# Two of the second half's experts, and its routing logits, computed in the first turn of an eight-head recurrent layer

## Chip, cores and metric

One Trainium2 chip, eight cores. Each core computes one of the eight batch entries on its own; nothing is exchanged between cores. The metric is device microseconds of the slowest core, lower is better. Engines are named as the profile names them: PE (TensorE matmul), ACT (ScalarE), DVE (VectorE), POOL (GpSimd), SP (the DMA queues).

## The reference, cut

Two layers follow each other on `x` of 1024 tokens by 128 channels per core. The first is a small recurrence with an FP4 feed-forward gate. The second is what this text is about:

```python
xn = layernorm(x)
# attention: 8 heads, gated delta rule over 1024 tokens
q, k, v = short_conv(xn @ Wq.T), short_conv(xn @ Wk.T), short_conv(xn @ Wv.T)
g = -exp(A_log) * softplus(xn @ Wfa.T @ Wfb.T + dt_bias); beta = sigmoid(xn @ Wb.T)
S = S * exp(g_t); delta = b_t * (v_t - k_t S); S = S + k_t delta; o_t = q_t S
s = (rmsnorm(o) * o_norm_w * sigmoid(gate)) @ Wo.T
# feed-forward: 4 experts, the one with the largest logit is taken per token
idx = argmax(xn @ Wg + bg)
y = gelu(xn @ W1[e] + b1[e]) @ W2[e] + b2[e]      # for e in 0..3
out = x + s * silu(y[idx])
```

The kernel computes all four experts for every token and picks one by comparing logits.

## The kernel before

Channels lie on the 128 partitions, tokens along the free dimension, all in fp32. The attention works head by head ("items" 0 to 7). For one item each engine has a list of named steps, written out by hand in tables, and runs strictly in that order. Semaphores hold a step back until its inputs are there, and everything behind it on the same engine waits too.

- `P` (Pa, Pk, Pq, Pv): projections into the two banks `wide`; ACT copies them out (L740 to L760, the copies of k, q and v are L760), DVE adds three taps of the short convolution to each of k, q and v (`T01` to `T23`, L951). The next projection may not overwrite `wide` before those three are done. `Pg` is the gate's projection.
- `Ba`, `Ue`, `Ul`, `E`, `F`: the decay. `H`: a logarithm and an exponential on 8 columns (L803, L805).
- `L0` to `L6`, `X1` to `X6`, `G0` to `G6`, `Y0` to `Y5`: the triangular inverse inside each chunk of 128 tokens, in seven levels over PE, ACT, DVE and POOL. `G6` on ACT (L789) is its end, `Ka` and `Kb` turn k.
- `C0r`, `C0d`, `C0s` to `C7s`: the recurrence over eight chunks, a chain in which PE, DVE or ACT, and PE again follow each other, since each needs the last one's result (rt L1054, dl L846, st L1059 and L1061).
- `O`, `N`, `R`, `W`: outputs, their norm, and the output projection.

A turn of the steady loop (`TURN`) runs the inverse of item i, the recurrence of item i-1 (steps with `-`) and the projections of item i+1 (steps with `+`). Ahead of the loop `FILL` does the first item's projections; the first turn is `TURN` for item 0 without the `-` steps; `LAST` holds item 7's inverse and recurrence with the end of item 6.

The feed-forward is spread into the places where the attention leaves room. It runs in two halves of 512 tokens. For each half and expert there are four units: `u` (PE, W1 times xn, two passes of 128x512), `v` (ACT, gelu, L701), `d` (PE, W2 times it, adding up over four units); then `w` (ACT, adds the bias and leaves the bank, L708), `l` and `m` (PE and ACT, one expert's logits, L715), and on DVE the comparing of logits and the choosing (`s` steps). Half 0 (units 0 to 15) is in `FILL`, half 1 (units 16 to 31, `l4` to `l7`) wholly in `LAST`. Half 0's weights lie in the tiles `kst`, `vs` and `q2`, which the attention then uses, so for half 1 the SP queue loads the weights again into `at`, `ar`, `cq`, `aw` and `sumt` (L374 to L380) while item 6's recurrence runs. `h` and `e` steps load ACT's function tables by hand (silu, and logarithm with exponential), others are put in by the compiler where a function needs one. `j` and `H0b` and the like are matmuls whose result nobody reads.

## Time and profile before

| | us |
|---|---|
| median of 2 runs | 596.49 (595.29 and 597.69) |
| profiled execution | 594.91 |
| its span, slowest core (core 7) | 593.1 |
| spans of the eight cores | 586.9, 586.8, 586.9, 592.2, 589.7, 586.9, 591.9, 593.1 |
| PE, DVE, ACT, POOL busy on core 7 | 521.4, 405.6, 373.4, 295.9 |

The span runs from the first to the last instruction of a core. The profiled execution's own time is 1.8 us more than the span of its slowest core. Up to about 80 us the first layer runs, then FILL to about 133.5, the first turn to 181.1, six steady turns to 491.1, and the last turn. Each page row names an engine's line of the kernel, what it writes and reads, how many there are, their busy time and mean, and the idle time of the engine ahead of them with what ended it. "PEclk" is the TensorE clock granted, as a share of full speed.

### The profile page before, as it was taken

The page shows a single profiled execution, that of the slowest core. Times are in us where ns is not written, and L with a number is a line of the kernel's source. Part 1 is how long each engine was busy: PE and PEld are TensorE (multiplying, and loading weights), DVE is VectorE, ACT ScalarE, POOL GpSimd, SP SyncE. Part 2 cuts the span into 40 slices and gives each one's busy share as a digit, 9 for nine tenths or more (in the row PEclk, how much of TensorE's full clock was granted, in tenths as well). Part 3 has the DMA queues.
Part 4 walks back from the last instruction along what each step waited for, and adds up shares of the span by engine and source line. Part 5 has one row for each costly group of instructions (what it writes and reads, how often), then busy time and mean ns, then how long its engine had stood idle before and what let it go on. Part 6 is the DMA issues. An engine that isn't in the chain of part 4 may idle for free.

```text
span 593.1 us, 21911 instructions; the slowest of 8 cores (586.8 to 593.1 us)
## 1 busy us (share of the span) xinstructions
PE 521.4 (88%) x9535; PEld 340.0 (57%) x9535; DVE 405.6 (68%) x676; ACT 373.4 (63%) x637; POOL 295.9 (50%) x331
## 2 busy tenths in 40 slices
PE   0787769968798899899999989999998997999996
PEld 0343433425476676566567666766765775866553
DVE  6989815585787888768778876868887685324116
ACT  3236868855557775775777577567757754347554
POOL 0000020049748767748766784877677486632000
PEclk9998979997789999999899999989999999579999
DMA  8900000000000000000000000000000002200000
GB/s 233 304 3 2 0 1 1 0 2 3 4 3 2 4 4 2 3 2 4 3 3 3 3 3 4 2 2 4 4 4 2 4 3 77 88 2 1 2 0 37
DMA packets 5376, 12.30 MB, mean 21 GB/s; under 512 B 480, under 2 KB 2592, under 8 KB 4896
## 3 DMA queue, kind: packets, MB, share of 16 engines
q1 hardware_dynamic: 5280, 10.89, 5.9%
q8 instruction: 76, 1.25, 0.9%
q14 instruction: 20, 0.16, 0.1%
HBM read 10.37 MB, written 0.52 MB: 18 GB/s over the span
## 4 chain that ended last, share of the span: by engine, by line
PE 57%; DVE 12%; ACT 8%; issue 7%; POOL 2%; DVEq 0%; SPq 0%; ACTq 0%; POOLq 0%
PE bank L398 42%; PE wide L398 13%; DVE ks L951 2%; DVE aw L934 1%; DVE al L937 1%; ACT aw L816 1%; DVE st L1061 1%; ACT at L808 1%; ACT at L740 1%; PE bank L403 1%; DVE sumt L973 1%; DVE gm L1021 1%; DVE small L976 1%; POOL kq L1144 1%; ACT L701 1%
## 5 line engine op out<-in xcount | busy, mean ns | idle before, releaser
L1144 POOL TENSOR_TENSOR kq<-kq,dec 128x512 f32<-128x512 f32 x96 | 113.9, 1187 | 60.8 <-PE bank L398 58.6
L398 PE MATMUL wide<-xn,packs 128*128 128x512 f32 x128 | 69.4, 669 | 4.0 <-SPq L109 2.9
L398 PE MATMUL bank<-kq,ks 128*32 128x32 f32 (+2 forms) x2944 | 66.3, 210 | 3.9 <-POOL ks L1147 3.6
L398 PEld LDWEIGHTS bank<-kq,ks 128*32 128x32 f32 (+1 forms) x2944 | 54.8, 120 | 21.6 <-issue 8.6
L1147 POOL TENSOR_TENSOR ks<-ks,dec 128x256 f32<-128x256 f32 x96 | 65.0, 677 | 0.0
L846 ACT ACTIVATE dl<-bank 128x128 f32<-128x128 f32 x64 | 17.8, 278 | 66.2 <-PE bank L398 66.1
L1144 POOL TENSOR_TENSOR kq<-kq,al 128x512 f32<-128x512 f32 x16 | 24.6, 1539 | 57.9 <-PE bank L398 57.9
L1061 DVE SCALAR_TENSOR_TENSOR st<-st,etot,bank 128x128 f32<-128x128 f32 x48 | 16.4, 341 | 45.0 <-PE bank L398 45.0
L398 PEld LDWEIGHTS bank<-gm,akk 32*32 32x32 f32 (+1 forms) x2432 | 37.4, 113 | 15.3 <-issue 7.6
L398 PE MATMUL bank<-gm,akk 32*32 32x16 f32 (+2 forms) x2432 | 42.7, 189 | 0.4 <-issue 0.3
L398 PEld LDWEIGHTS bank<-xb,gmc 32*32 32x32 f32 (+1 forms) x2304 | 29.2, 111 | 19.1 <-issue 10.1
L1132 POOL TENSOR_TENSOR o<-o,q 128x512 f32<-128x512 f32 x14 | 19.9, 1422 | 39.1 <-ACT o L854 39.1
L398 PEld LDWEIGHTS wide<-xn,packs 128*128 128x128 f32 x128 | 24.5, 211 | 24.7 <-issue 19.0
L1054 DVE TENSOR_TENSOR rt<-vs,bank 128x128 f32<-128x128 f32 x56 | 16.0, 286 | 31.0 <-PE bank L398 31.0
L398 PE MATMUL bank<-st,kq 128*128 128x128 f32 x112 | 27.4, 328 | 10.8 <-DVE st L1061 9.2
L951 DVE SCALAR_TENSOR_TENSOR cq<-wide,packs,cq 128x1023 f32<-128x1023 f32 (+2 forms) x24 | 30.4, 1267 | 8.3 <-ACT cq L760 8.0
L398 PE MATMUL bank<-xb,gmc 32*32 32x16 f32 (+1 forms) x2304 | 33.4, 187 | 2.3 <-ACT xb L782 1.1
L951 DVE SCALAR_TENSOR_TENSOR cv<-wide,packs,cv 128x1023 f32<-128x1023 f32 (+2 forms) x24 | 30.7, 1277 | 4.4 <-ACT cv L760 4.3
L1104 POOL MEMSET akk<- 128x1024 f32 x1 | 1.0, 951 | 64.6 <-POOLq L1232 64.6
L398 PEld LDWEIGHTS bank<-st,kq 128*128 128x128 f32 x112 | 18.6, 197 | 23.3 <-DVE st L1061 18.2
L951 DVE SCALAR_TENSOR_TENSOR ks<-wide,packs,ks 128x1023 f32<-128x1023 f32 (+2 forms) x24 | 30.6, 1275 | 1.1 <-ACT ks L760 0.9
L1021 DVE COPY_PREDICATED gm<-masks,bank 128x256 f32<-128x256 uint32 x40 | 19.6, 489 | 17.0 <-PE bank L398 16.8
(275 smaller groups left out, 1301.5 us busy)
## 6 DMA issues: line engine op xcount, KB each, us to landing
packs<-in_packs SPq DMA_DIRECT2D x1, 2104.0 KB, 17.0
z_wab<-in_wab SPq DMA_DIRECT2D x1, 1152.0 KB, 10.5
kst<-in_w SPq DMA_DIRECT2D x1, 1024.0 KB, 14.3
vs<-in_w SPq DMA_DIRECT2D x1, 1024.0 KB, 15.5
z_x_tok<-in_x SPq DMA_DIRECT2D x2, 256.0 KB, 5.7
z_x_chan<-in_x_t SPq DMA_DIRECT2D x1, 512.0 KB, 9.3
at<-in_w SPq DMA_DIRECT2D x1, 512.0 KB, 3.9
cq<-in_w SPq DMA_DIRECT2D x1, 512.0 KB, 3.5
```

Source lines behind the costliest of these rows:

```text
L398: return nc.tensor.matmul(out, lhsT, rhs, start=start, stop=stop, **tile)
L403: last = nc.tensor.transpose(chunk(out, g), chunk(src, 4 * half + g), ident)
L701: A((hid_late if late(n) else e_hid)[n % 4], bank[:], ACT.Gelu, bias=e_b1[:, e * F1 + f:e * F1 + f + 1]).then_inc(e_gelu, 1)
L740: A(at[:], wide[:], ACT.Abs, bias=z).then_inc(absz, 1)
L846: A(dl[:, c, :], b_c[:, 0:P], ACT.Copy).then_inc(dcopy, 1)
L951: V.scalar_tensor_tensor(dst, src, w, dst, ALU.mult, ALU.add).then_inc(conv, 1)
L1021: V.copy_predicated(in_chunks(first(gm[:], l), l), mask(by_row, l), in_chunks(packed(b_back[:, 0:256], l), l)).then_inc(gset, 1)
L1054: V.tensor_tensor(rt[:], chunk(vs[:, p, :], c), b_c[:, 0:P], ALU.subtract).then_inc(rsub, 1)
L1061: V.scalar_tensor_tensor(st[:, c + 1, :], st[:, c, :], etot[:, c:c + 1], b_c[:, 0:P], ALU.mult, ALU.add).then_inc(snew, 1)
L1132: G.tensor_tensor(o2[:, cols(half)], o2[:, cols(half)], q2[:, p, cols(half)], ALU.add).then_inc(oq2, 1)
L1144: G.tensor_tensor(x, x, ahead[:, part].unsqueeze(1).unsqueeze(3).to_broadcast([P, 2, n // 2, h]), ALU.mult).then_inc(lup, 1)
L1147: G.tensor_tensor(x, x, each(behind[:, part], h), ALU.mult).then_inc(lup, 1)
```

## The change

Units 16 to 23 and the four logit products of half 1 move from `LAST` to a new table `FIRST`, which replaces `TURN` for item 0. Experts 2 and 3 come first in half 1, experts 0 and 1 stay in `LAST` (`ORDER`). The weights get tiles of their own, so the second load of them and the waits on it are gone. The choice between experts 2 and 3 is made in the first turn; two masks are kept in a new tile `keep` until the end. `LAST` is in a new order throughout. The table `FILL` is written twice in the new file, and the second one holds: it is the old order but for POOL's `x` (two memsets), which moves to the end of `FIRST`, and for the names of DVE's two `s` steps. `TURN` is the same.

```diff
+ORDER = tuple((0, n) for n in range(E1)) + ((1, 2), (1, 3), (1, 0), (1, 1))
+FILL_UNITS, FIRST_UNITS = E1 * F1, (E1 + 2) * F1
+NARROW_UNITS = FIRST_UNITS + F1
...
+FIRST = {
+    "pe": """Va l4 +Pa L1a Vb l5 H0b L1b +Pk l6 l7 X1 L2a L2b u16 H1c G1 X2 L3a u17 d16 L3b u18 +Pq u19 d17 G2 X3 L4a
...
+    "act": """Sv H Va m4 e3 +Ba +Ue m5 +Ul m6 L1 Vb m7 +Pk X1 L2 +F v16 v17 v18 h6 +Pq X2 L3 +Sk v19 v20 X3 w4 +Z v21
...
-    "pool": """L0a L0b J x""".split(),
+    "pool": """L0a L0b J""".split(),
...
+        keep = sb("keep", [P, T])
-        w1_late, w2_late, wg_late = (at, ar), (cq, aw), sumt
+        mid_hid = [half_of(x[:, 1, :], n) for x in (kst, vs) for n in range(2)]
+        kept = [half_of(keep[:], n).bitcast(U32) for n in range(2)]
+        up_bank = lambda n: (b_ups[n % 3] if n < FILL_UNITS or n >= NARROW_UNITS else b_o[0] if n < FIRST_UNITS else b_x[0])
+        b_down = (b_g[1], b_o[0], b_g[1], b_o[0], b_o[1], b_o[1], b_x[1], b_g[1])
...
-            steps(0, 0, before=False)
+            for s in FIRST[engine]:
+                if s[0] == "+":
+                    step(s[1:], 1, 1)
+                else:
+                    step(s, 0, 0)
...
-            for n in range(2):
-                sp.wait_ge(dcopy, upto(dcopy, ITEMS - 2, 3 * n + 1))
-                sp.dma_start(w1_late[n].rearrange("p (e k) -> p e k", k=F1 * P),
-                             e["w1_in"][:, 2 * n:2 * n + 2]).then_inc(late_in, 16)
...
                 if s == "u":
+                    (g, e), f = ORDER[n // F1], n % F1
+                    if n == FILL_UNITS:
+                        pe.wait_ge(e_log, 2 * E1)
+                    after(pe, e_gelu, n if FILL_UNITS <= n < NARROW_UNITS else n - 2)
+                    mm(up_bank(n)[:], chunk(e_w1[:, e], f), xn[:, cols(g)]).then_inc(e_up, 1)
...
                 if s == "z" and n == 0:
-                    pe.wait_ge(late_in, 80)
                     pe.wait_ge(stat, upto(stat, ITEMS - 1))
...
                     pe.wait_ge(vsd, upto(vsd, i))
+                    if i == 0:
+                        pe.wait_ge(e_out, E1 + 2)
...
+            def choose_upper():
+                dve.wait_ge(e_sel, CHOICES + 5)
+                dve.wait_ge(e_out, E1 + 2)
+                V.copy_predicated(e_y[4], e_above[1], e_y[5]).then_inc(e_sel, 1)
+            def choose_lower():
+                dve.wait_ge(e_sel, CHOICES + 6)
+                dve.wait_ge(e_out, E1 + 4)
+                V.copy_predicated(e_y[6], kept[0], e_y[7]).then_inc(e_sel, 1)
+                dve.wait_ge(e_sel, CHOICES + 7)
+                V.copy_predicated(e_y[4], kept[1], e_y[6]).then_inc(e_sel, 1)
...
                 if s == "x":
-                    pool.wait_ge(e_sel, CHOICES)
+                    pool.wait_ge(e_sel, CHOICES + 6)
...
-        e = dict(q2=q2, kst=kst, vs=vs, w1=kst[:].rearrange("p two (a f) -> p (two a) f", f=F1 * P),
+        e = dict(w1=sb("e_w1", [P, E1, F1 * P])[:], w2=sb("e_w2", [P, E1, F1, P])[:], wg=sb("e_wg", [P, E1, P])[:],
```

Below are rows of the compiled programs, each the line, the operation, what it writes and reads, the shape, and how often it stands in a row. `wide<-xn,packs` is a projection; a product of `xn` with `e_w1` is a `u`, with `e_wg` an `l`, one that reads `e_w2` a `d`; `gm,akk` is an `X` step, `xb,gmc` a `G`, `kq,ks` an `L`.

PE before, the start of the first turn, from `M4` on:

```order
L398 MATMUL wide<-gam,square 128x8
L398 MATMUL bank3<-kq,ks 32x2x16 x32
L398 MATMUL wide<-xn,packs 128x512 x2
L403 MATMUL bank7<-square,cv 128x128 x4
L398 MATMUL bank4<-xn,square 128x256
L398 MATMUL bank4<-gm,akk 32x16 x32
L398 MATMUL bank2<-kq,ks 32x2x16 x16
L398 MATMUL wide<-xn,packs 128x512 x2
L398 MATMUL bank5<-xb,gmc 32x16 x32
```

PE after, the same place:

```order
L406 MATMUL wide<-gam,square 128x8
L411 MATMUL bank7<-square,cv 128x128 x4
L406 MATMUL bank6<-xn,e_wg 128x512
L406 MATMUL wide<-xn,packs 128x512 x2
L406 MATMUL bank3<-kq,ks 32x2x16 x16
L411 MATMUL bank7<-square,cv 128x128 x4
L406 MATMUL bank6<-xn,e_wg 128x512
L406 MATMUL bank4<-xn,square 128x256
L406 MATMUL bank3<-kq,ks 32x2x16 x16
L406 MATMUL wide<-xn,packs 128x512 x2
L406 MATMUL bank6<-xn,e_wg 128x512 x2
L406 MATMUL bank4<-gm,akk 32x16 x32
```

`Va` and a logit product now stand ahead of the next item's first projection, and three more logit products around its second.

ACT before, from the copies of `Ba` (`at`, `ar`) to the copy of the q projection:

```order
L814 ACTIVATE al<-at 128x1024
L816 ACTIVATE aw<-at 128x1024
L782 ACTIVATE xb<-bank4 128x256
L803 ACTIVATE small<-small 128x8
L805 ACTIVATE small<-small 128x8
L760 ACTIVATE ks<-wide,packs 128x1024
L798 ACTIVATE vs<-bank7,small 128x128 x4
L770 ACTIVATE akk<-bank2 128x64x4
L819 ACTIVATE al<-al,packs 128x1024
L735 ACT_TABLE_LOAD
L770 ACTIVATE akk<-bank3 128x32x8
L822 ACTIVATE ks<-ks 128x1024
```

ACT after, from the exponential's end to the q projection's copy (the line of gelu is L709, that of the logits L722):

```order
L722 ACTIVATE o2<-bank6,e_vec 128x512
L765 ACTIVATE ks<-wide,packs 128x1024
L787 ACTIVATE xb<-bank4 128x256
L775 ACTIVATE akk<-bank2 128x64x4
L824 ACTIVATE al<-al,packs 128x1024
L709 ACT_TABLE_LOAD
L709 ACTIVATE kst<-bank6,e_vec 128x512 x2
L709 ACTIVATE vs<-bank6,e_vec 128x512
L740 ACT_TABLE_LOAD
L765 ACTIVATE cq<-wide,packs 128x1024
L787 ACTIVATE xb<-bank4 128x256
L775 ACTIVATE akk<-bank3 128x32x8
```

Three gelus and two table loads now stand ahead of the copy of q. In the whole first turn there are nine table loads where there were four.

PE before, the beginning of item 7's recurrence, from `C0d` (`bank6<-vs,gmt`):

```order
L398 MATMUL bank6<-vs,gmt 128x128
L398 MATMUL wide<-cv,cq 128x512
L398 MATMUL bank6<-dl,kst 128x128
L398 MATMUL wide<-xn,at 128x512
L398 MATMUL bank6<-st,kq 128x128
L398 MATMUL bank2<-xn,ar 128x512
L398 MATMUL bank6<-rt,gmt 128x128
L398 MATMUL wide<-xn,sumt 128x512
```

PE after, a little later in the same recurrence:

```order
L406 MATMUL wide<-al,e_w2 128x512
L406 MATMUL bank6<-rt,gmt 128x128
L406 MATMUL bank6<-dl,kst 128x128
L406 MATMUL bank5<-cv,e_w2 128x512
L406 MATMUL bank6<-st,kq 128x128
L406 MATMUL bank4<-xn,e_w1 128x512
```

Before, each step of the recurrence has a matmul of the feed-forward behind it, in places two; after, there are places with none (`rt,gmt` and `dl,kst` stand side by side).

## Rows read from the trace of the kernel before

**Rows 1.** Spans and mean granted clock of two cores.

```profile
core 5: 586.9 us, clock 0.965
core 7: 593.1 us, clock 0.951
```

**Rows 2.** Stretches of core 7: length, busy time and count by engine, PEclk, DMA share, GB/s.

```profile
133.50:181.10 47.60, 40.42 (x1103) 27.77 (x1103) 34.54 (x45) 26.99 (x44) 34.85 (x40) 0.79 0.01 3
181.10:232.70 51.60, 47.91 (x1151) 33.90 (x1151) 41.02 (x68) 35.34 (x62) 37.66 (x41) 1.00 0.01 3
491.10:520.80 29.70, 26.49 (x733) 21.12 (x733) 11.59 (x29) 12.22 (x29) 20.95 (x26) 0.73 0.27 82
520.80:552.40 31.60, 31.54 (x353) 19.59 (x350) 9.81 (x19) 21.29 (x33) 7.03 (x10) 0.93 0.01 2
552.40:580.10 27.70, 27.70 (x108) 15.64 (x107) 6.21 (x18) 14.22 (x26) 0.00 (x0) 1.00 0.00 1
580.10:593.10 13.00, 8.53 (x33) 4.31 (x31) 8.52 (x13) 5.33 (x9) 0.00 (x0) 1.00 0.11 41
```

**Rows 3.** Stretches of core 5 in its last turn, up to item 7's C0d.

```profile
490.80:516.50 25.70, 22.16 (x732) 17.15 (x733) 11.59 (x29) 12.13 (x29) 20.45 (x26) 0.93 0.32 95
516.50:546.10 29.60, 29.55 (x355) 18.61 (x349) 9.82 (x19) 21.25 (x33) 7.49 (x10) 1.00 0.01 2
```

**Rows 4.** Timeline of PE in item 7's recurrence: start, duration, work, idle before.

```profile
554.76 1.02 PE L398 MATMUL bank<-xn,ar 128*128 128x512 f32 x2
555.62 0.38 PE L398 MATMUL bank<-rt,gmt 128*128 128x128 f32 x2
555.85 1.02 PE L398 MATMUL wide<-xn,sumt 128*128 128x512 f32 x2
```

**Rows 5.** Timeline of PE where no feed-forward work lies in the recurrence.

```profile
493.96 0.49 PE L398 MATMUL bank<-rt,gmt 128*128 128x128 f32 x2
494.82 0.49 PE L398 MATMUL bank<-dl,kst 128*128 128x128 f32 x2 [0.37 <-ACT dl L846]
...
495.75 0.49 PE L398 MATMUL bank<-st,kq 128*128 128x128 f32 x2
496.61 0.49 PE L398 MATMUL bank<-rt,gmt 128*128 128x128 f32 x2 [0.38 <-DVE rt L1054]
```

**Rows 6.** Timeline of ACT in the first turn, four of its rows.

```profile
138.95 1.11 ACT L740 ACTIVATE at<-wide,packs 128x1024 f32<-128x1024 f32 x1 [3.33 <-PE wide L398]
...
144.56 1.10 ACT L760 ACTIVATE ks<-wide,packs 128x1024 f32<-128x1024 f32 x1
...
157.25 1.11 ACT L760 ACTIVATE cq<-wide,packs 128x1024 f32<-128x1024 f32 x1 [1.18 <-PE wide L398]
...
180.31 0.59 ACT L789 ACTIVATE gmt<-bank 64x512 f32<-64x512 f32 x1 [0.39 <-PE bank L398]
```

**Rows 7.** Timeline of DVE in the first turn: taps of k, last tap of v, M3.

```profile
149.79 3.88 DVE L951 SCALAR_TENSOR_TENSOR ks<-wide,packs,ks 128x1023 f32<-128x1023 f32 x3
...
170.28 1.27 DVE L951 SCALAR_TENSOR_TENSOR cv<-wide,packs,cv 128x1021 f32<-128x1021 f32 x1
...
176.71 0.72 DVE L973 STREAM_TRANSPOSE sumt<-wide 128x512 f32<-128x512 f32 x1 [1.65 <-PE wide L398]
```

**Rows 8.** Timeline of DVE, the last of five comparing operations of one half.

```profile
581.42 0.69 DVE L897 TENSOR_TENSOR kst<-aqk,q 128x512 uint32<-128x512 f32 x1
```

**Rows 9.** Groups by line: the gelu of a unit (its first 16).

```profile
L701 ACT ACTIVATE kq<-bank,e_vec 128x512 f32<-128x512 f32 x16 | 10.6, 690 | 4.5 <-PE bank L398 4.5
```

**Rows 10.** Timeline of ACT in the last turn: table loads ahead of L803 and L805.

```profile
498.22 1.28 ACT L803 ACT_TABLE_LOAD   x1
...
499.74 1.28 ACT L805 ACT_TABLE_LOAD   x1
```

**Rows 11.** Timeline of PE in the first turn: item 1's first projection, item 0's C0d.

```profile
135.07 3.78 PE L398 MATMUL wide<-xn,packs 128*128 128x512 f32 x4
...
181.10 0.46 PE L398 MATMUL bank<-vs,gmt 128*128 128x128 f32 x2
```

More of the change, by code:

```diff
@@ new lines @@
+    "act": """-C0d Sv e3 L1 -C1d +Ba +Ue -C2d +Ul X1 -C3d H +Pk Va -C4d L2 +F h4 -C5d L3 +Sk X2 Vb -C6d +Pq L4 -C7d +Z
+        X3 Pg -Oa +Sq e5 -Ob +Pv L5 X4 +Q L6a L6b -Na X5 -Nb h6 X6 Ka Kb G6""".split(),
+    "dve": """-C0s -C1r G0 Y0 L0 -C1s -C2r L1 -C2s -C3r +E -C3s G1 -C4r +T01 -C4s +T02 -C5r +T03 L2 Y1 -C5s -C6r L3
+        -C6s G2 -C7r +T11 Y2 +T12 +T13 L4 +D G3 +Sq Y3 +T21 L5 +T22 G4 +T23 Y4 L6a L6b +Dq -Ra -Rb G5 -Wa Y5 -Wb
+        +M3 Eg +M4 Eq""".split(),
+    "pool": """L1a L1b L2a L2b L3a L3b L4a L4b L5a -Oa -Ob L5b L6a L6b +L0a +L0b +J""".split(),
+}
@@ L225, in l1_attention @@
         b_c, b_m = b_o = bank[6:8]
-        q2, kst, vs = e["q2"], e["kst"], e["vs"]
+        q2, kst, vs = (sb(n, [2, T]) for n in ("q2", "kst", "vs"))
         half_of = lambda ap, n: ap[:, n * HALF:(n + 1) * HALF]
@@ new lines, in l1_attention @@
+        hid_late = [half_of(x[:], n) for x in (cv, al) for n in range(2)]
+        late_y = [half_of(ks[:, 0, :], n) for n in range(2)]
+        e_y = [y_out[:, 0:HALF], half_of(st[:].rearrange("p c v -> p (c v)"), 0),
+               half_of(st[:].rearrange("p c v -> p (c v)"), 1), half_of(dl[:].rearrange("p c v -> p (c v)"), 0),
+               y_out[:, HALF:T], half_of(dl[:].rearrange("p c v -> p (c v)"), 1), late_y[0], late_y[1]]
+        e_logit = [half_of(x[:], n) for x in (osb, o2) for n in range(2)]
@@ L324, in l1_attention, with steps @@
         out_sent = sem("out_sent", 0)
-        late = lambda n: n >= EARLY_UNITS
         def turns(engine, step):
-            def steps(i, p, before=True, behind=True):
+            def steps(i, p):
                 for s in TURN[engine]:
                     if s[0] == "-":
-                        if before:
-                            step(s[1:], i - 1, 1 - p)
+                        step(s[1:], i - 1, 1 - p)
                     elif s[0] == "+":
-                        if behind:
-                            step(s[1:], i + 1, 1 - p)
+                        step(s[1:], i + 1, 1 - p)
                     else:
@@ L461, in last_item @@
                 if s[0] == "S":
-                    pe.wait_ge(e_gelu, NARROW_UNITS + 6 + half)
+                    pe.wait_ge(e_gelu, UNITS - 2 + half)
                     pe.wait_ge(sqr, upto(sqr, i))
@@ L885, in compare @@
             def compare(g):
-                l, above = (logit_late, above_late) if g else (e_logit, e_above)
+                l = e_logit
                 done = CHOICES * g
```

187 lines of the change are left out of this document (85 added, 102 removed).

## The prediction

> **What bounds the kernel now.** First the spans by core: most cores end near core 5's 586.9 us, core 7 at 593.1 sets the time [rows 1]. Then the stretches. In a steady turn PE is busy 47.9 of 51.6 us at a granted clock of 1.00 [rows 2]: that turn is PE's, and the change leaves it alone. The first turn takes 47.6 us with PE busy 40.4, but at a clock of 0.79, so a good part of that busy time is slowness, not work, and no other engine is near full (DVE 34.5, POOL 34.9, ACT 27.0) [rows 2]. There a chain sets the pace: projection into `wide`, copy by ACT, three taps on DVE, next projection. The last turn has three parts. Item 6's recurrence, 491.1 to 520.8, runs at a clock of 0.73 on core 7 and takes 29.7 us; core 5 does it in 25.7 at 0.93 [rows 2, 3]. The end of item 7's inverse (29.6 us on core 5, PE busy 29.55) and item 7's recurrence (27.7 us, PE busy all of it) are PE's alone [rows 2, 3]. The end, 13.0 us, is a chain of norm, product and output.
>
> **The unit moved.** A `u`, `d` or `l` is two passes of 128x512. From one start to the next matmul's start it holds PE 0.86 us (554.76 to 555.62), a recurrence matmul 0.23 (555.62 to 555.85) [rows 4]. 8 `u`, 8 `d` and 4 `l` move: 20 x 0.86 = 17.2 us of PE work leaves the last turn and enters the first.
>
> **Item 7's recurrence.** From C0d to C7d lie 21 links. Before, 23 feed-forward matmuls lie in them: 23 x 0.86 = 19.8, 21 x 0.22 = 4.6, and 3.3 for Oa and two products of the norm: 27.7, the row. After, 13 remain, but five links have nothing in them, and a bare link doesn't take 0.22: from `rt` to `dl` it is 0.86 (493.96 to 494.82), from `st` to `rt` 0.86 (495.75 to 496.61), since ACT or DVE lies between [rows 5]. So 13 x 0.86 + 4.6 + 3.3 + 5 x (0.86 - 0.22) = 22.3, a gain of 5.4. Of ten matmuls taken out a third comes back as waiting.
>
> **After C7d.** One unit (0.86) and a quarter us of what lies with it stood between C7d and Ob; both are now ahead of C7d: gain 1.1. The comparing leaves DVE there, five operations of 0.69 [rows 8], but the last `rb` was not what ended the run, so that is worth nothing.
>
> **End of item 7's inverse.** Of 12 feed-forward matmuls in this part two stay: 10 x 0.86 = 8.6 us less PE work. Both halves of L5 and Vb move in from the part ahead, about 1.7. That leaves 22.7 of core 5's 29.6. It will not be reached: the matmuls covered waits. By following the new order I find these uncovered: `Pg` for ACT's copy of Vb 1.3, X4 and X5 for DVE's part of G3 and G4 0.6 and 0.7, `Ka` and `Kb` for DVE's sum of item 6 some 1.0, X6 and G6 about 0.9. So about 27.2, a gain of 2.4.
>
> **Item 6's recurrence.** One unit is in it now. POOL's chain gets L2 earlier, X3 and L5 no longer stand in front of the recurrence. H and its two table loads stay in ACT's way, now ahead of L1 instead of behind X1. I take 3.0, from nothing to 4.5. The second load of the weights, DMA share 0.27 [rows 2], is over long before `z0` waits for it and costs nothing before or after.
>
> Last turn together: 5.4 + 1.1 + 2.4 + 3.0 = 11.9 us less, 9 to 15.
>
> **First turn.** I follow the new order from M4 at 133.5, which doesn't move.
> 1. Va and l4 stand ahead of item 1's first projection. At the half clock of that place (1.2 of 2.4 GHz; four passes of the projection take 3.78 [rows 11], twice 1.88) they cost 1.6: its copy on ACT starts at 140.4 instead of 138.95 [rows 6].
> 2. Between it and the copy of k ACT now does m5, m6, m7 (about 0.69 each, like a gelu [rows 9]), L1 and Vb: the copy of k starts at about 149.1 instead of 144.56 [rows 6].
> 3. DVE ends the taps of k at 157.7, not 153.7 [rows 7]. Behind them stand five comparing operations, 3.4 us [rows 8], which ACT's next steps cover.
> 4. Three gelus (2.1) and two table loads (1.28 each [rows 10]) stand ahead of the copy of q, and each of these `u` waits for the gelu before it, as they share one bank: copy of q at about 160 instead of 157.25 [rows 6], v's projection 4.5 later.
> 5. `Sq` and v23 each want another table and stand between two taps of v for DVE: the last tap ends at about 181.7 instead of 171.55 [rows 7]. Here most is lost.
> 6. M3 then starts at about 186 instead of 176.7 [rows 7], the copy of G6 on ACT at 190.4 instead of 180.3 [rows 6], and in the new order Ka and Kb stand behind it and behind a table load: C0d about 193.6 instead of 181.1 [rows 11].
>
> That is 12.5 later. The walk takes every wait in series, and POOL's chain for item 1 moves by less (about 9), so that the next turn can give a little back: I take 11. From below the cost is bounded by PE: its work from item 1's first projection to G6 is 28.3 us at full clock plus 17.2, begun at 136.7: it can't be through ahead of 183, 3 us later than now. From above by the clock: a stretch of 20 us at half clock on the fuller PE adds up to 8, so 19 with the 11. POOL's `x` (two memsets of 0.95) moves behind item 1's J and is covered by POOL's waits for PE in the turn behind, where it is busy 37.7 of 51.6 us [rows 2].
>
> At one place the Trainium skill bears on this. The row shows a load ahead of L803 and another ahead of L805 [rows 10], and the new first turn has the same pair. ScalarE: Activation LUTs, on table sets, has a logarithm followed by an exponential at one load, as one set holds both. By that rule the first turn would be 1.3 us shorter, and the sum with it; the rows decide for two loads.
>
> **Sum.** 594.9 + 11 - 11.9 = 594.0 for the profiled execution. The median of the runs stands 1.6 above it (596.5), so 595.6, rounded to 595.5. What a measurement of this kernel can tell from no change is about 2%, 12 us; this is no change.
>
> **Rivals.**
> - *The first turn takes the work nearly free* (0.17). For: PE's clock there is 0.79 and idle gaps are many; fuller work could hold the clock up, and the cost falls to PE's bound of 3. Against: the table loads and the gelus on ACT don't depend on PE's clock. 594.9 + 3 - 11.9 + 1.6 = 587.6, and 584.5 if the last turn gives its 15.
> - *Slower: the half clock in a full first turn* (0.13). Before, half clock there fell in part on time in which PE waited anyway. Now the u-v-d steps are on the path. A half-clock stretch of 20 us on them costs 8: 603.5, and 606 if also the last turn gives only 9. It decides if the clock in the first turn stays under about 0.75. For: 0.79 now. Against: PE has 17 us more of wide matmuls, which leave less idle time.
> - *The last turn falls to half clock* (0.07). With the matmuls gone PE idles between recurrence steps, and item 6's recurrence, which has such bare steps, ran at 0.73 [rows 2]. Then the 19.1 us of work (22.3 less the five waits) double in about half of the part: 10 us more, 605.5. Against: steady turns hold 1.00. The Trainium skill names this mechanism (TensorE: Matmul & The Clock Gate, what's actually happening): an idle PE drops to the lower clock; by that rule alone the gain of the recurrence is lost.
> - *Forecast*: cost and gain near each other (0.63).
>
> **Numbers.** 595.5; low 585 takes in the free first turn with most of the last turn's best, high 606 the half clocks. Faster by over 2% (under 584.6) takes the whole first rival and more: 0.10. Slower by over 2% (over 608.4) needs two of the bad cases: 0.09. Same 0.81.
>
> **What would show it.** Item 0's C0d at about 192 on core 7, with DVE's last v tap near 181; if it is under 186 the first turn was cheaper than I say. The recurrence of item 7 in 22 to 23 us, with idle time of about 0.4 before bare `dl` and `rt` matmuls. X4 to C0d of item 7 in about 17.5. Steady turns at 51.6. I'm wrong if steady turns change, if the last turn gains under 8 or over 16, or if the first turn grows by under 5 or over 17.

## The result, and the profile after

The changed kernel took 614.1 us (median of 11 runs, 610.3 to 646.4) where the kernel before, run beside it, took 597.1 (median of 10): a ratio of 1.028, 95% interval 1.026 to 1.031. It is slower; the prediction was 595.5 us. The profiled execution took 611.1 us. (In some executions of any of these kernels the cores of one die show a lower clock all through and take some 20 to 30 us more; ratios leave those out, the cores compared below are undisturbed ones, and where a kernel has too few such executions only its cores are compared.)

Spans by core of the changed kernel, to be held against [rows 1]:

```profile
core 4: 600.2 us, clock 0.966
core 5: 609.0 us, clock 0.958
core 6: 609.4 us, clock 0.961
core 7: 609.1 us, clock 0.958
```

Stretches of core 7, in the columns of [rows 2]: first turn, the turn behind it, item 6's recurrence, the end of item 7's inverse, item 7's recurrence, the end:

```profile
133.90:200.80 66.90, 55.61 (x1141) 32.82 (x1141) 40.49 (x53) 41.01 (x62) 39.59 (x43) 0.92 0.01 2
200.80:253.70 52.90, 49.76 (x1150) 34.64 (x1150) 39.71 (x64) 35.33 (x62) 34.31 (x38) 0.97 0.01 3
512.80:542.70 29.90, 23.48 (x634) 17.91 (x634) 11.08 (x29) 12.78 (x26) 18.58 (x23) 0.80 0.01 3
542.70:574.40 31.70, 26.65 (x435) 18.92 (x429) 8.90 (x17) 16.08 (x29) 9.24 (x12) 0.87 0.01 2
574.40:596.90 22.50, 20.63 (x88) 12.24 (x86) 6.07 (x18) 8.20 (x16) 0.00 (x0) 1.00 0.01 1
596.90:609.10 12.20, 7.78 (x30) 4.19 (x30) 6.00 (x9) 7.06 (x10) 0.00 (x0) 1.00 0.11 43
```

Against [rows 2], on core 7: first turn 66.9 for 47.6, +19.3 (medians over the cores: 66.5 for 50.1); the last turn's four parts +0.2, +0.1, -5.2 and -0.8, together -5.7; the six turns between, 312.0 for 310.0, +2.0; M4 0.4 later. That is the 16.0 us between 609.1 and 593.1. So the first turn cost 8 us more than the 11 I gave it, and the last turn gave 6 less than the 11.9. Both are outside what the prediction allowed (5 to 17, and 8 to 16).

Two readings of the first turn before the experiments. PE is busy 15 us more and idle 11.3 instead of 7.2: the moved work did not go into the idle places, it brought its own. And its clock is 0.92, not 0.79. The timeline of ACT on core 7 (start, duration, work, idle before) shows where the walk of the prediction left the run:

```profile
157.93 1.28 ACT L740 ACT_TABLE_LOAD   x1
159.23 1.11 ACT L765 ACTIVATE cq<-wide,packs 128x1024 f32<-128x1024 f32 x1
...
169.54 0.69 ACT L709 ACTIVATE kst<-bank,e_vec 128x512 f32<-128x512 f32 x1 [5.70 <-PE bank L406]
...
173.84 1.11 ACT L765 ACTIVATE cv<-wide,packs 128x1024 f32<-128x1024 f32 x1 [0.42 <-PE wide L406]
...
182.93 0.38 ACT L787 ACTIVATE xb<-bank 128x256 f32<-128x256 f32 x1
...
197.55 0.59 ACT L794 ACTIVATE gmt<-bank 64x512 f32<-64x512 f32 x1 [0.59 <-PE bank L406]
198.16 1.28 ACT L740 ACT_TABLE_LOAD   x1
```

And DVE's, the steps between the taps of v:

```profile
175.93 0.43 DVE L1043 COPY_PREDICATED gm<-masks,bank 128x256 f32<-128x256 uint32 x1 [8.63 <-PE bank L406]
...
179.65 1.27 DVE L973 SCALAR_TENSOR_TENSOR cv<-wide,packs,cv 128x1022 f32<-128x1022 f32 x1
...
185.79 0.43 DVE L1043 COPY_PREDICATED gm<-masks,bank 128x256 f32<-128x256 uint32 x1 [2.88 <-PE bank L406]
...
187.09 1.24 DVE L973 SCALAR_TENSOR_TENSOR cv<-wide,packs,cv 128x1021 f32<-128x1021 f32 x1
```

The copy of q starts at 159.2 (predicted: about 160). The copy of v is at 173.8, 3 later than the walk had it. The last tap ends at 188.3, predicted 181.7: it waits behind G4, and G4 behind two things. One is the copy of X4 at 182.9, whose matmuls PE ended at 177.2 and which stood in ACT's queue behind v23. The other is d20 to d22, which stand ahead of G4 (`xb,gmc`) in PE's queue:

```profile
182.10 2.12 PE L406 MATMUL bank<-kst,e_w 128*128 128x512 f32 x4
184.06 1.02 PE L406 MATMUL bank<-vs,e_w 128*128 128x512 f32 x2
185.01 0.72 PE L406 MATMUL bank<-xb,gmc 32*32 32x16 f32 x64
```

From there the 7 us stay: G6's copy 197.6 for 190.4, C0d 200.8 for 193.6.

### The profile page after: what moved, and what is told of

The parts are those of the page before. It is cut to its first block, busy times and chain, and to the rows that moved or that the text cites. A ratio compares the mean times of both kernels' runs of the same rounds, so it can differ in the third digit from the quotient of the medians.

```text
span 609.4 us, 21906 instructions; the slowest of 8 cores (600.2 to 609.4 us)
## 1 busy us (share of the span) xinstructions
PE 524.0 (86%) x9533; PEld 338.5 (56%) x9533; DVE 406.2 (67%) x676; ACT 379.1 (62%) x642; POOL 296.8 (49%) x331
## 4 chain that ended last, share of the span: by engine, by line
PE 61%; DVE 10%; issue 8%; ACT 8%; DVEq 0%; SPq 0%; ACTq 0%
PE bank L406 48%; PE wide L406 11%; PE bank L411 1%; DVE ks L973 1%; ACT aw L821 1%; DVE st L1083 1%; ACT at L745 1%; DVE al L959 1%; DVE aw L956 1%; ACT at L813 1%; DVE gm L1043 1%; DVE sumt L995 1%; DVE small L998 1%; ACT L709 1%; ACT dl L851 1%
## 5 line engine op out<-in xcount | busy, mean ns | idle before, releaser
L406 PE MATMUL wide<-xn,packs 128*128 128x512 f32 x128 | 68.1, 659 | 2.9 <-SPq L111 2.9
L406 PEld LDWEIGHTS bank<-kq,ks 128*32 128x32 f32 (+1 forms) x2944 | 54.6, 118 | 28.3 <-issue 19.3
L1169 POOL TENSOR_TENSOR ks<-ks,dec 128x256 f32<-128x256 f32 x96 | 65.7, 685 | 0.0
L1166 POOL TENSOR_TENSOR kq<-kq,al 128x512 f32<-128x512 f32 x16 | 24.7, 1544 | 53.9 <-PE bank L406 53.8
L1076 DVE TENSOR_TENSOR rt<-vs,bank 128x128 f32<-128x128 f32 x56 | 16.1, 287 | 31.7 <-PE bank L406 31.6
L406 PE MATMUL bank<-dl,kst 128*128 128x128 f32 x112 | 27.4, 326 | 5.2 <-ACT dl L851 4.0
```

What stands on the lines that cost most here:

```text
L406: return nc.tensor.matmul(out, lhsT, rhs, start=start, stop=stop, **tile)
L1076: V.tensor_tensor(rt[:], chunk(vs[:, p, :], c), b_c[:, 0:P], ALU.subtract).then_inc(rsub, 1)
L1166: G.tensor_tensor(x, x, ahead[:, part].unsqueeze(1).unsqueeze(3).to_broadcast([P, 2, n // 2, h]), ALU.mult).then_inc(lup, 1)
L1169: G.tensor_tensor(x, x, each(behind[:, part], h), ALU.mult).then_inc(lup, 1)
```

## The experiments

Each version is named e1 to e18. Ratios are to the kernel before. "The ladder" is the triangular inverse, the steps L, X and G. `f`, `g`, `k`, `q` and `r` in the edits are unread matmuls of the identity with the normalized input, put in to give PE work and nothing else.

### The last turn: is it the order, or PE's clock?

Item 6's recurrence was to gain 3.0 and gained nothing, at a clock of 0.80 with PE idle 6.4 of 29.9 us. Before, cores differed: 29.7 us at 0.73 and 25.7 at 0.93 [rows 2, 3]. First the order (e4): H, with its two table loads, back behind X1.

```diff
-    "act": """-C0d -C1d H L1 X1 -C2d Sv L2 -C3d y0 ...
+    "act": """-C0d L1 -C1d -C2d X1 H Sv L2 -C3d y0 ...
```

> The changed kernel with ACT's H (logarithm and exponential with two table loads, 3.0 us) in the last turn back behind X1 as before, instead of ahead of L1. In the new order PE stands 1.9 us for L1 and then falls to half clock for 20 us on every core. Theory H (this wait starts the half clock): item 6's recurrence falls from 30 us to about 26 and the time by 3 to 5 us. Rival (the half clock comes from the feed-forward matmuls that are missing further on): it falls by 1 us or nothing.

Measured: ratio 1.032 (1.010 to 1.053). The recurrence takes 30.8 to 32.6 us on the eight cores where the changed kernel has 29.9 to 30.8, and on core 7 stands at a clock of 0.71. H was not the cause:

```profile
510.80:543.40 32.60, 25.46 (x635) 19.27 (x635) 11.11 (x29) 12.43 (x26) 18.57 (x23) 0.71 0.01 3
```

Then work for PE where it was idle, wide and nine times (e6):

```diff
-... -C2r X1 ... -C4r L3a -C4d -C4s ... -C6s G2 -C7r X3 ... Vb Pg
+... -C2r f0 f0 X1 ... -C4r f0 f0 L3a -C4d f0 -C4s ... -C6s f25 G2 -C7r f25 X3 ... Vb f25 f25 Pg
+                if s[0] == "f":
+                    pe.wait_ge(e_gelu, int(s[1:]) or FIRST_UNITS)
+                    mm(b_x[0][:], ident, xn[:, 0:HALF])
```

> The changed kernel with nine extra 512-column matmuls (identity by the normalized input, into bank b_x[0], that nobody reads) at the places in item 6's recurrence in the last turn where TensorE was idle for 0.4 to 1.9 us: two before X1, two before L3a, one before the link C4s, one before G2, one before X3, two before Pg. Nothing of the computation is changed. Clock theory (the gaps and narrow work of this recurrence let TensorE fall to 1.2 GHz, which stretches it): the half-clock time between C0d.6 and C7d.6, about 20 us on every core of the changed kernel, shrinks to under 10, the recurrence goes from 29.9-30.8 us to 25.5-28, and the whole is 2 to 5 us faster than the changed kernel (609 to 612 on its 614). Order theory (the recurrence is long for ScalarE's order, X1 and the levels waiting behind H and the other copies): the recurrence stays at 30 or becomes longer by the fillers, 30 to 32, half clock or not. A third: wide work in the idle places does not bring the clock back, half clock stays near 20 us.

Core 0, the same two parts. The first is no shorter, since the `f25` wait for ACT's gelu of u24 (2.5 us) and each costs about 1 us, but the clock rose and the part behind it fell from 31.7 to 28.8:

```profile
509.20:540.00 30.80, 27.54 (x648) 17.44 (x648) 11.45 (x29) 12.61 (x26) 18.58 (x23) 0.89 0.01 3
540.00:568.80 28.80, 25.14 (x445) 17.72 (x434) 8.51 (x16) 16.07 (x29) 9.24 (x12) 1.00 0.01 2
```

Narrower, and without that wait (e11):

```diff
+... -C2r g g g X1 ... -C4r g g g L3a -C4d g -C4s ... -C6s g g G2 -C7r g X3 ... Vb g g Pg
+                if s == "g":
+                    mm(b_inv[:, 256:], ident, xn[:, 0:256])
```

> The changed kernel with eleven unread 256-column matmuls (identity by normalized input, 0.5 us each) where TensorE is idle in item 6's recurrence in the last turn; unlike the nine wide ones tried before, they wait for no gelu. Nothing of the computation is changed. Clock theory: half clock between C0d.6 and C7d.6 falls from 20 us to under 10 on most cores, the recurrence from 30 to 26-28 us, the whole 2 to 4 us under the changed kernel. Order theory: the recurrence stays at 29 to 31 us and the total the same.

```profile
508.50:533.90 25.40, 23.27 (x655) 17.29 (x655) 10.74 (x28) 12.63 (x26) 18.59 (x23) 1.00 0.01 3
533.90:563.10 29.20, 24.62 (x438) 17.60 (x433) 9.19 (x18) 16.10 (x29) 9.24 (x12) 1.00 0.01 2
```

The recurrence takes 25.4 us on all eight cores, the clock is 1.00, the spans are 597.6 to 603.5 us instead of 600.2 to 609.4, and the ratio to before is 1.017 (1.012 to 1.022) where the changed kernel has 1.028. (The edit holds twelve matmuls, one more than the expectation counts.) Matmuls that nobody reads make the kernel some 6 us faster. This shows the cause of 7 us in the last turn: PE at 1.2 GHz, 4.5 us in the recurrence and 2.5 in the part behind it.

The counter-test (e5) takes wide work away from the kernel before: the last turn's u16 to u23, d16 to d23 and l4 to l7 on 8 of their 512 columns (the result of those units is left out).

> The kernel before, with the same 20 matmuls (units 16 to 23 and the four logit products) done on 8 columns where they stand in the last turn; half 1's experts 0 and 1 and its logits are then not computed. It is what their leaving can bring at best with the order of before. If the last turn is PE's alone: 17 us less, 580. By my forecast's reckoning (a third comes back as waits): 12 less, 585. If the chains behind bind already: 8 less or under, 589 or more.

```profile
517.40:547.10 29.70, 27.46 (x359) 21.67 (x349) 10.92 (x19) 20.90 (x33) 8.86 (x11) 0.79 0.01 2
547.10:574.10 27.00, 25.72 (x107) 16.45 (x108) 6.20 (x18) 13.99 (x26) 0.00 (x0) 0.91 0.00 1
```

Ratio 0.998 (0.994 to 1.002): 17 us of PE work gone and nothing gained. Core 7's two parts go from 31.6 and 27.7 us [rows 2] to 29.7 and 27.0, at clocks of 0.79 and 0.91 instead of 0.93 and 1.00. The expectation's last line, 589 or more, gave waiting chains as its reason, but PE waits only 2.2 and 1.3 us in these parts, and the lower clock takes back more than that.

### The first turn: volume, tables, clock or order?

**The fill.** The file has two tables FILL, and the second, which holds, keeps the order of before. With the second taken out (e1):

> The changed kernel without the second table FILL, which overrides the first: so the new order of the fill written in the change is in force (ScalarE starts with gelus and reads Ba later; TensorE puts two more up matmuls ahead of Pk). Nothing of the computation is changed. If the fill as it runs, with the order of before, were what costs the time, this would give back up to the 17 us; by my reading of the two traces the fill ends at the same time in both kernels (M4.0 at 133.5 us) and is no part of the loss, so the new order moves the total by its own merit alone, between -4 and +6 us of the changed kernel, and the first turn behind it stays at 66 to 68 us.

M4 comes at 131.1 to 136.7 us (132.0 to 134.5 in the changed kernel), and the first turn takes 65.7 to 68.6 us (65.9 to 68.4). The fill is no part of the loss.

**Size.** The changed kernel with the 20 moved matmuls on 8 columns (e2); with the gelus of that turn as an identity, so without their table loads (e3); with both small at once (e12, whose edit follows in part):

```diff
-                    mm(up_bank(n)[:], chunk(e_w1[:, e], f), xn[:, cols(g)]).then_inc(e_up, 1)
+                    width = 8 if FILL_UNITS <= n < FIRST_UNITS else HALF
+                    mm(up_bank(n)[:, 0:width], chunk(e_w1[:, e], f), xn[:, cols(g)][:, 0:width]).then_inc(e_up, 1)
...
-                    A(hidden(n), up_bank(n)[:], ACT.Gelu, ...
+                    A(hidden(n)[:, 0:width], up_bank(n)[:, 0:width], ACT.Identity if mid else ACT.Gelu, ...
```

> The changed kernel, with the 20 moved matmuls (8 u, 8 d, 4 l of the first turn) done on 8 columns instead of 512, so that half 1's experts 2 and 3 and its logits are not computed. All waits, gelus, table loads and DVE steps of the first turn stay. Theory W (PE's added 17.2 us are what the first turn pays, because PE is full there): the time falls by 14 to 17 us, from 614 to 597 to 600, the first turn (M4 to item 0's C0d) from about 67 us back to 50 to 53. Theory T (ACT's order and its five more table loads are what it pays): the time falls by less than 7 us and the first turn stays above 60 us.

> The changed kernel with an identity in place of the gelu in units 16 to 23 of the first turn (those experts' values are then wrong), so that four of the nine table loads of the first turn (1.28 us each, 5.1 us) are gone, with nothing else moved. Theory T: each load lies on the path between a projection and its copy, 5 us or more fall away, 609 or less. Theory W: PE is behind anyway, 0 to 2 us fall away, 612 to 614.

> The changed kernel in which the work moved to the first turn has almost no size: its twenty matmuls (eight up, eight down, four logits) stream 8 columns instead of 512, its eight gelus work on 8 columns as an identity, so that no table is loaded for them; w4, w5, m4 to m7 and the comparison s2 stay. The result of experts 2 and 3 of the second half is left out by this. The orders of all engines are those of the change. Volume theory (TensorE's added work of 17 us is simply added to a turn that had no room for it, because its idle places of before are waits of the ladder and not spare time): M4.0 to C0d.0 falls from 66-68 us to 50 to 54. Order theory (the new order of the steps is itself slow): it stays above 60, as in the two kernels that shrank only TensorE's or only ScalarE's part (64 to 70 us). Clock theory: TensorE falls to 1.2 GHz for 20 us or more of it and gives back 5 to 10 us, so 56 to 62.

Ratios 1.030 (1.013 to 1.047) for e2 and 1.026 (1.020 to 1.032) for e12. The first turn of each (matmuls narrow, core 7; without tables, core 4; both, core 7):

```profile
133.50:198.30 64.80, 51.99 (x1140) 38.84 (x1141) 40.31 (x53) 41.01 (x62) 39.52 (x43) 0.70 0.01 3
```

```profile
134.00:200.50 66.50, 55.78 (x1140) 32.49 (x1141) 40.88 (x53) 35.46 (x58) 39.94 (x43) 0.92 0.01 2
```

```profile
131.20:195.70 64.50, 52.49 (x1141) 39.37 (x1141) 39.04 (x53) 32.20 (x58) 39.25 (x43) 0.70 0.01 3
```

The volume theory's 50 to 54 us failed, and so did the tables: 5.5 us of ACT's time gone, and the turn on core 4 takes 66.5 us as it did with them. But the rows say why shrinking shows so little: PE is still busy 52 us, for 55.6, at a clock of 0.70 instead of 0.92. Most of the work that was taken out came back as slowness. Half the width (e15) was to part clock from order, with matmuls ahead of M4 and in the last turn to hold the clock, as below:

> The first of these, with the moved work at half its size: the twenty matmuls on 256 of their 512 columns, the eight gelus as an identity on 256 columns without table loads, in the order of the change. The result of experts 2 and 3 of the second half is left out by this. At 8 columns the turn took 63 to 66 us, with 40 us of it at 1.2 GHz, so clock and order could not be told apart there. Now TensorE keeps enough wide work for its clock. Order theory: M4.0 to C0d.0 stays at 60 to 64 us with less than 10 us at half clock. Volume theory: 8 to 10 us of TensorE work less than the kernel with full units, so 54 to 57 us. Clock theory: under 58 only if the half clock goes below 10 us; if it is 20 us or more, 62 to 66.

Core 5:

```profile
135.20:196.70 61.50, 49.44 (x1140) 34.60 (x1141) 40.95 (x53) 33.74 (x58) 39.64 (x43) 0.86 0.01 3
```

61.1 to 63.8 us on the eight cores, PE idle some 12 of them; ratio 1.011 (1.004 to 1.018). The clock did not hold (0.81 to 0.86, some 17 us at half clock and more), so clock and order are not parted here either. But PE's idle time is the same 11 to 12 us as in the full kernel: it is the part that no size touches.

**Order.** Three orders of the same work: the change's own and two others. The first of these (e7) moves Pq, Pv and the G steps ahead of units, copies X2 ahead of v17 and X4 ahead of v23, and puts the silu load where ACT waits:

```diff
-    X2 L3a u17 d16 L3b u18 +Pq u19 d17 G2 X3 L4a L4b d18 u20 L5a d19 u21 +Pv u22 L5b G3 X4 ... +M4 G6 Ka Kb
+    X2 L3a +Pq u17 d16 L3b u18 d17 G2 X3 L4a u19 +Pv L4b d18 u20 L5a G3 d19 u21 X4 L5b u22 ... Ka Kb +M4 G6
```

> The changed kernel with another order of the first turn alone; the same instructions. TensorE's Pq of item 1 goes ahead of u17 and d16, Pv ahead of d18 and u20, G3, G4 and G5 ahead of units, Ka and Kb ahead of G6; ScalarE copies X2 and X4 ahead of the gelus v17 and v23, Pv ahead of v21, the silu table is loaded while it waits for X6 (not ahead of Ka); VectorE copies L4 ahead of v's taps, and the choice s3 goes behind Eg. Chain theory (the first turn is long because ladder, taps and copies stand in line behind unit steps in fixed orders; TensorE is idle 10.6 of its 67.3 us): M4.0 to C0d.0 becomes 58 to 62 us instead of 66.3 to 68.4, and the whole 6 to 8 us faster than the changed kernel. Volume theory (the added TensorE work of 17 us is the price, whatever the order): 64 to 67 us, the whole the same within 2 us. Clock theory: the wait that goes is given back, since TensorE falls to 1.2 GHz for longer in the same turn (over 15 us).

Ratio 1.028 (1.024 to 1.032), first turn 65.9 to 68.3 us: the 58 to 62 of the chain theory failed. With e6's matmuls in the last turn as well (e8):

> Both edits at once: the other order of the first turn, and the nine unread wide matmuls in the last turn. If the two gains are independent the total is the sum of those of the two kernels measured beside it: by the chain and clock theories 8 to 12 us under the changed kernel, so 602 to 606 where it has 614 and the kernel before has 597; by the volume and order theories nothing. None of the theories expects it under the kernel before, since 17 us of TensorE work stay in the first turn.

Ratio 1.023 (1.019 to 1.027). The first turn stays at 65.9 to 68.2 us; what there is of a gain is the last turn's. Then with the clock held: eight 256-column matmuls ahead of M4 (`k`, into `b_o[0]`) and the last turn of e11, first in the change's order (e13), then in the other (e14).

> The changed kernel with the unread 256-column matmuls in item 6's recurrence of the last turn, as in the run that brought that recurrence to 25.4 us, and eight more ahead of the fill's M4, where TensorE waits 5.3 us and then runs its first 7 us of the first turn at 1.2 GHz. Nothing of the computation is changed. If the first turn's excess over before (some 17 us) is the clock's, the dip behind M4.0 goes and the turn falls from 66-68 to 60 us or less. If it is the order's, the dip goes and the turn is 63 to 66 us, as in the two kernels whose moved work was shrunk to almost nothing. Whole: 596 to 602 us by the span of the slowest core.

> The same, with the other order of the first turn (Pq and Pv earlier, X2 and X4 copied ahead of gelus, G3 to G5 ahead of units, K ahead of G6). Alone that order left the turn at 66 us. If TensorE at 1.2 GHz was what took its gain back, it shows now: 4 us or more under the kernel beside it. If TensorE's volume in order is the limit (56 us busy of 66), within 2 us of it.

Core 7 of both:

```profile
132.10:194.10 62.00, 52.12 (x1140) 31.30 (x1141) 39.68 (x53) 40.86 (x62) 39.16 (x43) 0.97 0.01 3
```

```profile
132.70:197.60 64.90, 54.51 (x1141) 30.89 (x1141) 37.67 (x53) 41.34 (x62) 32.75 (x40) 0.95 0.01 3
```

The other order is no better (e14 has 1.016, 1.011 to 1.022). e13 shows the clock's share: on its six undisturbed cores the turn takes 62.0 to 66.9 us, as the clock in it goes from 0.97 down to 0.87. Last, an order taken from before, units put between (e17):

> The changed kernel with the whole moved work at full size, the clock-keeping matmuls (eight ahead of M4, twelve in the last turn's recurrence), and a first turn written from the order of before: the ladder's steps L1a, L1b, X1 and so on and the convolutions stand where the kernel before has them, and l4 to l7, u16 to u23, d16 to d23 are put between them; ScalarE copies X2 and X4 at once, all of k's and q's steps come ahead of gelus, the comparison s2 stands behind G3, Pg and the K steps stand after the units. Nothing of the computation is changed. In the change's order the ladder started 5.7 us later than before (L1a behind l4 and Pa), the copy of X4 came 5.6 us after its matmuls, and the turn took 62.0 to 66 us even with the clock kept, 61.3 to 63.8 with half the work. Order theory: 54 to 59 us now, the whole 590 to 597 (span of the slowest core 588 to 595), as fast as the kernel before. Volume theory: twenty matmuls and eight gelus cost what they cost in any order, 62 to 66 us. If the half clock comes with the denser narrow work, over 15 us of it, then 60 to 63.

63.8 to 66.4 us, PE idle 11 of them, on core 7 at a clock of 0.97: the order theory's 54 to 59 failed. Three orders, and in each PE idles 9 to 12 us. What differs is where. The groups of PE's instructions in the turn, with the idle time ahead of them behind the second bar, first the changed kernel, then e17, both core 7:

```profile
L406 PE MATMUL bank<-kq,ks 128*32 128x32 f32 (+2 forms) x400 | 9.1, 207 | 5.7 <-issue 3.6 <-DVE aqc L1028 1.6 <-DVE aqk L1019 0.5
L406 PE MATMUL bank<-gm,akk 32*32 32x16 f32 (+2 forms) x304 | 5.1, 186 | 2.8 <-issue 2.3 <-ACT akk L775 0.6
```

```profile
L407 PE MATMUL bank<-xn,e_w 128*128 128x512 f32 x16 | 8.9, 638 | 3.7 <-ACT kst L713 2.7 <-ACT vs L713 0.5 <-ACT o L726 0.4
L407 PE MATMUL bank<-xn,e_wg 128*128 128x512 f32 x8 | 5.3, 756 | 6.0 <-ACT osb L726 4.8 <-ACT o L726 1.2
```

In the change's order 8.5 of 11.3 us stand ahead of the ladder's products. In e17, where the ladder goes first, 9.7 of 11.3 stand ahead of the units' `u` and the logit products, nearly all for ACT's reading of the one before.

**Volume alone.** The run that settled most (e18): the kernel before, with 20 matmuls of a unit's size in its first turn, for which nobody waits. Thirteen (`q`) wait for nobody, the last seven (`r`) only until ACT has read the bank they write.

```diff
-    """L1a -C0d -C0s L1b -C1r +Pa -C1d Va H0b ... X2 -C5d Vb -C5s +Pq ... L5b X4 L6a H4a G4 L6b -Na X5 -Nb G5
+    """L1a -C0d -C0s L1b q -C1r +Pa q -C1d Va H0b q ... X2 q -C5d Vb -C5s +Pq q q ... L5b r X4 r L6a H4a r G4 r L6b -Na X5 r r -Nb r G5
+                    if s == "r":
+                        pe.wait_ge(gact, upto(gact, 0))
+                    mm(b_o[0][:], ident, xn[:, 0:HALF])
```

> The kernel before with twenty extra matmuls of a unit's size (128x512, identity by normalized input, result unread) spread over the first turn, and nothing else: no gelu, no table load, no comparison, no changed order of any other step; the last turn keeps its units. Nothing of the computation is changed. Volume theory (TensorE is the bound of the first turn, so 20 matmuls are added to it nearly in full, and what the clock gives back is small): M4.0 to C0d.0 goes from 47.6-50.7 us to 60 to 66, TensorE busy 54 to 57 us in it. Order theory (the cost is that the ladder and the convolutions stand behind gelus, tables and copies): without those the turn grows by 5 us or less beyond what the idle places (7 us) take, 52 to 57 us. By my prediction's bound (17.2 us of work begun at once, half clock gone) it would be 50 to 52.

Core 7, first turn and the one behind:

```profile
131.40:184.00 52.60, 52.59 (x1142) 31.37 (x1142) 33.49 (x45) 27.21 (x44) 33.24 (x39) 0.96 0.01 3
184.00:238.70 54.70, 49.24 (x1153) 35.19 (x1151) 42.97 (x68) 35.26 (x62) 39.35 (x42) 0.97 0.01 3
```

Beside core 7 of e13 (62.0 us, PE busy 52.1, clock 0.97) PE has as much to do, 52.6 us at 0.96, and does it in 52.6. So the 20 matmuls by themselves cost the first turn 52.5 to 53.7 less 50.1 (medians), about 3 us: they fill the idle places (7.2 us on core 7, now none) and the clock is 0.96 instead of 0.79. The volume theory's 60 to 66 failed, the order theory's 52 to 57 came out. The rest of the changed kernel's 66.5 is 11 us in which PE waits, and 2 to 3 in which it is slower. The rows above say how the waits come with the units being a chain: `u` waits for the gelu before it (one bank), the gelu stands in ACT's queue between copies that the ladder waits for, `d` waits for the gelu. That is read from rows and not shown by an edit of its own: e13 and e18 differ in the whole order too, and DVE, with the comparing and choosing in it, is busy 39.7 us in the one and 33.5 in the other.

The whole kernel pays more than those 3 us. The six undisturbed cores of e18 have spans of 593.8 to 600.5 us, median 599.8; the eight of before have 586.8 to 593.1, median 588.3. Of these some 11 us the first turn has 3 and the turn behind it 3.5 (54.9 for 51.4, medians), and 1 to 2 each lie in the five turns after that, in item 6's recurrence and in the end of item 7's inverse. On core 7 that recurrence is at a clock of 0.63:

```profile
496.60:527.60 31.00, 28.23 (x732) 22.90 (x732) 11.58 (x29) 12.23 (x29) 21.00 (x26) 0.63 0.26 80
```

### Does the clock make the kernel before faster?

Three 256-column matmuls in the last turn (e10); those and 17 more in the fill's end and the first turn (e9; eight of them ahead of M4, not in the cut); the same with eight in the last turn (e16):

```diff
-... X1 H1a ... -C3d H1c -C3s ...        (last turn)
+... X1 k H1a ... -C3d H1c k k -C3s ...
-... +Pk G1 -C3d L2b L3a ... H1c -C4s L3b ... Vb -C5s +Pq ... L5a      (first turn)
+... +Pk g g G1 -C3d L2b g L3a ... H1c -C4s g g g L3b ... Vb -C5s g g +Pq ... g L5a
```

> The kernel before with three unread 256-column matmuls in the last turn's recurrence of item 6: one ahead of H1a, two ahead of the link C3s, where TensorE waited 0.5 and 1.5 us. Nothing of the computation is changed. Clock theory: the cores that spent 10 to 20 us of that recurrence at 1.2 GHz spend 3 to 7, their last turn is 2 to 4 us shorter (C0d.6 to C7d.6 25.5 to 27 on all cores), and since the slowest core sets the time the whole is 1 to 4 us under before. Its rival: half clock follows the narrow matmuls themselves and not the waits, nothing changes, within 1 us of before.

> The same three, and eighteen more 256-column matmuls in the fill's end (eight ahead of M4, where TensorE waits 5.3 us) and in the first turn's idle places (ahead of G1, L3a, L3b, Pq and L5a: 5.8 us of waiting in all). Nothing of the computation is changed. Clock theory: the 17 to 27 us at 1.2 GHz between 131 and 167 us of the kernel before shrink to under 12, M4.0 to C0d.0 goes from 47.6-50.7 to 44-47 us, the whole 3 to 7 us under before, 590 to 594. If the first turn's length is set by the ladder on GpSimd, VectorE and ScalarE, the clock comes back and the turn stays at 47 to 50 us. If waits, not wideness, were needed to be filled more densely, half clock stays over 15 us and the fillers cost up to 2 us.

> The kernel before with unread 256-column matmuls in the fill's end and in the first turn, as in the run that brought M4.0 to C0d.0 to 43.5-45 us, and eight instead of three in the last turn's recurrence of item 6 (five more: behind G1, L4a, C5s, Vb and L5a). Nothing of the computation is changed. The run with three left 7 to 17 us of that recurrence at 1.2 GHz. If five more keep the clock, C0d.6 to C7d.6 goes from 28-30 to 25.5-27 us, the whole 592 to 595 against 597; if they only cost their 2.5 us, 596 to 599.

Ratios 1.006 (0.999 to 1.013), 1.000 (0.996 to 1.004) and 1.001 (0.996 to 1.007). Core 7 of e9, first turn and the one behind:

```profile
131.60:175.10 43.50, 37.11 (x1120) 26.79 (x1120) 33.45 (x45) 26.98 (x44) 35.18 (x39) 1.00 0.02 4
175.10:231.00 55.90, 50.51 (x1152) 36.01 (x1151) 43.04 (x67) 35.22 (x62) 39.34 (x42) 0.94 0.01 3
```

The first turn is down from 47.6 to 43.5 us (50.1 to 44.6 in the medians), as the clock theory has it, but the turn behind takes 55.9 instead of 51.6 with 7 us at 1.2 GHz from 192, and item 6's recurrence takes 27.8 to 30.5 (25.5 to 29.6 before). (The first turn and the fill hold seventeen of them, not eighteen.) The gain is given back, and the clock is not all of the reason. On core 0 the turn behind is at 1.00 and takes 53.8 us where the kernel before has 50.6:

```profile
177.80:231.60 53.80, 48.27 (x1151) 34.06 (x1151) 42.93 (x68) 35.32 (x62) 39.33 (x42) 1.00 0.01 3
```

In e16 item 6's recurrence is at 1.00 on three undisturbed cores and still takes 27.8 to 27.9 us, not 25.5 to 27: the fillers cost what the clock gives. No version that ran beats the kernel before.

## Why the prediction was wrong, point by point

- **First turn, steps 1 to 4 of the walk:** near, and in part by luck. The first copy was predicted at 140.4 and came at 139.6, the copy of k at 149.1 and came at 147.6, k's taps ended at 154.9 instead of 157.7, since DVE's sums ahead of them took 3.8 us and not 5.2. The copy of q came at 159.2 for 160: two of the three gelus ahead of it waited 2.7 and 1.6 us for their `u`, which took up most of the lead.
- **Step 5, "here most is lost": the failed step.** It gave the time from q's copy to v's last tap too little: 29.1 us came for 21.7. I followed v's projection and two tables and not the ladder beside them. X4's copy 5.7 us behind its matmuls, DVE's wait of 8.6 for G3 and 2.9 for G4, ACT's 5.7 for u20, all are a unit step standing ahead of a ladder step or the reverse. Step 6 then only carried it on: 7.2 us in G6's copy, 7.2 in C0d. With item 6's recurrence and the end of item 7's inverse (below) this is the miss.
- **"I take 11"** out of a walk of 12.5, since POOL moved less and the next turn could give back. It gave nothing back: the turn behind took 52.9 for 51.6.
- **The bound from below (PE, 3 us):** it was reckoned against core 7's 47.6 us, and there e18 adds 5.0; the 3 holds against the median of 50.1. The 28.3 us of PE work in it is 3 too small: in e9, at a clock of 1.00, the same stretch takes 41.8 us, less 6.4 idle and 3.9 for nine fillers, so 31.5. And it is the price in that turn of work that waits for nobody, and units are not such work. Filling the idle places with them did not use those up: PE idles 11.3 us, not 7.2 less what was put in.
- **The bound from above (19):** the turn grew by 19.3, but by waits. The half clock that was to bring it there became less: 0.92 over 66.9 us where before has 0.79 over 47.6.
- **Rival "the first turn nearly free":** half of its reason holds, the clock did go up, 0.79 to 0.92. e13, with 0.97 where the changed kernel has 0.92, shows what more of it buys: 62.0 us for 66.9 on core 7, far from 47.6.
- **Rival "half clock in a full first turn":** it was to decide under 0.75, and the clock was 0.92; the turn became as long for another reason.
- **Item 6's recurrence, 3.0:** failed. +0.2, and every core is now at what the slowest had: 29.9 to 30.8 us. e11 gives the sizes: the order is worth the 25.4 us that cores 1, 2 and 5 had already (25.5 to 25.8), so about nothing against them and 4.3 against core 7, and the half clock takes it back. The 3.0 had no term for the clock.
- **End of item 7's inverse, 27.2:** failed, 31.7. e11's 29.2 with 4.6 of waits says the waits were right (4.5) and 2 us of work, one of them e11's own two matmuls, and 2.5 of clock were missing.
- **Item 7's recurrence, 22.3:** right, 22.5. The bare links are there, with the wait of the prediction, at a clock of 1.00:

```profile
581.19 0.38 PE L406 MATMUL bank<-rt,gmt 128*128 128x128 f32 x2
581.94 0.49 PE L406 MATMUL bank<-dl,kst 128*128 128x128 f32 x2 [0.37 <-ACT dl L851]
```

- **After C7d, 1.1:** right within 0.3.
- **Rival "the last turn falls to half clock" (0.07):** right in kind and in the wrong part. I put it into item 7's recurrence, which kept 1.00; it came in item 6's and the part behind. Between e11 and the changed kernel lie its 7 us. Here the Trainium skill's rule (TensorE: Matmul & The Clock Gate, what's actually happening), that activity releases the clock and its absence takes it away, is borne out by e11's rows: matmuls put where PE was idle, and 1.00 for 0.80. In e2 and e12 PE was busy 52 of 64.5 us by the record and had 0.70 all the same.
- **The table loads:** 1.28 each, as the rows of before had them, and H's pair is there, at 131.1 ahead of L808 and at 133.1 ahead of L810. Worth nothing here: e3 took four others away without gain.

## What to carry to other kernels

Idle time of an engine is room, in the turn itself, for work that waits for nobody: 17 us of it cost the first turn 3 us, though the whole kernel some 11. A chain of steps through two engines brought more waiting here than it filled, so its price has to be walked with the steps that stand beside it in each queue, not only with those it delays directly. Taking work off PE is worth its duration only while the clock holds: before trusting a saving, look at the granted clock of the stretches that will be left thin, and try the same saving with narrow matmuls or unread fillers in its place, which parts volume from clock in two runs. And look past the turn that was changed, at the whole span. The slowest core can be slow by its clock alone (29.7 us at 0.73 and 25.7 at 0.93 for the same work [rows 2, 3]), so a saving has to be reckoned against the faster cores too: for item 6's recurrence it was none against them.
